# The f16 cast of the per-sample kernels on ScalarE, between VectorE's multiplication and subtractions

## The chip, the cores and the metric

The kernel runs on the 8 cores of one Trainium2 chip, the same program on each, with no exchange between cores. Every core computes all 64 channels of the first layer for all 32 images, and 8 of the 64 output channels of the second layer (which 8 is told by the order in which its inputs' channels are laid out). The metric is the device time of the slowest core in microseconds (us). TensorE (PE in the rows; PEld are its weight loads) multiplies matrices, VectorE (DVE), ScalarE (ACT) and GpSimd (POOL) work element by element, and SyncE (SP) issues the DMA transfers. Each engine runs its own instructions in the order of the program; they wait for each other by semaphores that only count upwards.

## The reference

Two residual layers on `x` of shape (32, 64, 56, 56), float32:

```python
def _L0_conv_ref(x, fc1_w, fc2_w, fc2_b, cog_weight, weight):
    pooled = x.mean(axis=(2, 3))
    h = jax.nn.relu(pooled @ fc1_w.T)
    kern = (h @ fc2_w.T + fc2_b).reshape(B, C, CH)
    cw = jnp.einsum('bct,otij->bocij', kern, cog_weight)
    dyn_w = jax.nn.sigmoid(cw) * weight[None]
    ...  # 3x3 convolution of each image with its own dyn_w

def _L1_conv_ref(...):
    om = conv3x3(x, w_off) + b_off
    dy, dx, m = om[:, :9], om[:, 9:18], jax.nn.sigmoid(om[:, 18:])
    ...  # bilinear sampling of x at (row + dy, column + dx) for each of 9 taps, times m,
    ...  # sum with w over taps and channels, + b, batch norm, gamma, beta, relu

x = x + _L0_conv_ref(_gn(x), ...)
x = x + _L1_conv_ref(_gn(x), ...)
```

`_gn` is a group norm with 32 groups. The change lies in `dyn_w`, the per-sample kernels of the first layer.

## The kernel before

**Pairs, bands, slots.** The images go through in 16 pairs (q), an image in each half of the 128 partitions; a picture of 56 rows is cut into 7 bands (b) of 8 rows; a band's work is written in 8 slots (h). The main loop runs over steps q from -3 to 15 and bands 0 to 6, and every engine walks the same loop with its own instructions. In one step, work for different pairs stands side by side: pair q is sampled and weighed (second layer), pair q+1 is normalized for the second layer, pair q+2 is convolved (first layer), and for pair q+3 statistics are taken and per-sample kernels are made.

**The per-sample kernels of pair q+3.** In bands 4 and 5 TensorE multiplies out `cw` in four halves (L467), and ScalarE turns each into `sig` by a sigmoid (L706, slots 3 and 4). In band 5 for the first image and band 6 for the second, VectorE multiplies `sig` with the weights (the gate, L951, at the end of slot 0) and in slot 3 splits the product (`dyn_split`): a cast to f16 into `dw`, part 0 (L958), then three subtractions that leave the remainder in part 1 (L965). The convolutions of that pair, a step later, read both parts.

**Sampling.** For every band TensorE spreads the offsets of the next band over the image columns, two taps at a time, into one bank `Db` (L563, spread 0 to 4 in slots 1, 2, 3, 4, 7). ScalarE takes the absolute value out of the bank (column distance, L794) and makes a tent of it (L802) in the same slots. A spread waits until the distance before it has been read out. In slot 2 ScalarE also makes the row distance (L786), for which VectorE's row tents (L1030, slot 1) wait. In each slot TensorE samples (L586), VectorE weighs what was sampled (L1044), and after each second slot sums it (L1053). TensorE may be at most two row pairs ahead of VectorE. The rest of TensorE's row is the offset convolution (L525), the projection (L540) and the first layer's convolution (L494).

**What stands near the change.** ScalarE writes the f16 parts of the normalized pictures, `b_high` (L740), in slots 3 and 6 of bands 2, 4, 5 and 6, and GpSimd subtracts behind it (`b_low`, L1259). VectorE's `offsets` (L1007, L1012) stand in slot 4, right behind `dyn_split` in slot 3.

Of the kernel before, what the change touches and what calls it, by code (L numbers as in the profile page):

```python
# [10 lines left out]
ACT = mybir.ActivationFunctionType  # L11
# [11 lines left out]
BANDS = H // BAND  # L23
# [74 lines left out]
NORM2_AT, B_HIGH_AT = 0, (3, 6)  # L98
SIGMOID_AT = (3, 4)
GATE_AT, SPLIT_AT = 0, 3  # L100
SMALL_AT = (2, 4)
KERNELS_AT = 2
SCALE_AT = 4
# [24 lines left out]
def build(nc, x, fc1t, fc2t, fc2b, cogt, w0t, wofft, boff, w1t, bias1, gamma, beta,  # L128
          ident_d, grp_d, sel_d, sel_all_d, ramp_d, rows_d, mix_d, tap_rows_d, image_rows_d, out):
    with ExitStack() as ctx:  # L130
        def sb(name, shape, dt=F32):
            return ctx.enter_context(nc.sbuf_tensor(name, shape, dt))
# [4 lines left out]
        def sem(name):  # L137
            return ctx.enter_context(nc.semaphore(name))
# [42 lines left out]
        sig = sb("sig", [128, 2, TAPS * C])  # L181
        dw = sb("dw", [128, 2, 2, 2, TAPS * C], F16)
# [47 lines left out]
        s = {n: sem(n) for n in names.split()}  # L230
# [6 lines left out]
        def steps():  # L237

            for q in range(-3, PAIRS):
                for b in range(BANDS):
                    g = BANDS * q + b
                    yield q, b, *(g + d if 0 <= g + d < PAIRS * BANDS else None for d in (1, 2))

        def is_pair(q):
            return 0 <= q < PAIRS
# [5 lines left out]
        def norm1_out(q, c):  # L253

            return xn2 if q == 0 and c % 2 else xn1

        def gn1_bank(q):


            return Vs[1] if q in (1, 2) else Cv  # L260
# [4 lines left out]
        def z_groups(g):  # L265
            b = g % BANDS
            return range(z_need(b - 1) if b else 0, z_need(b))
# [159 lines left out]
        def _(pe):  # L427
# [176 lines left out]
            for q, b, g1, g2 in steps():  # L604
# [3 lines left out]
                for h in range(2 * RPS):  # L608
# [11 lines left out]

                    if b == 0 and is_pair(q + 1) and h in SMALL_AT:
                        (gn2_mean if h == SMALL_AT[0] else gn2_var)(q + 1)
                    if b == 2 and is_pair(q + 3) and h in SMALL_AT:
                        (gn1_mean if h == SMALL_AT[0] else gn1_var)(q + 3)
                    if b == 3 and is_pair(q + 3) and h in SMALL_AT:
                        (hidden if h == SMALL_AT[0] else kernels)(q + 3)
                    if b in (4, 5) and is_pair(q + 3) and h in SMALL_AT:
# [67 lines left out]
        def _(act):  # L695
            f = nc.scalar.activation
# [5 lines left out]
            def sigmoids(q, j):  # L702
                if j == 0 and q:
                    act.wait_ge(s["dw_lo"], 2 * q)
                act.wait_ge(s["cw_pe"], 4 * q + j + 1)
                f(sig[:, j // 2, (j % 2) * HC:(j % 2 + 1) * HC], gn1_bank(q)[:, 0:HC], ACT.Sigmoid).then_inc(s["sig_a"], 1)  # L706

            def norm1(q, c):
                i = CHUNKS * q + c
                act.wait_ge(s["gn1_v"], 7 * q + 5)  # L710
                if q or c >= 2:
                    act.wait_ge(s["a_lo"], 2 * (i if q else i - 1))
                f(norm1_out(q, c)[:, :], xa[:, q % 3, c * CPX:(c + 1) * CPX], ACT.Identity, scale=sc1[:, :],
                  bias=bi1[:, :]).then_inc(s["nrm1"], 1)
# [42 lines left out]
            def offset_high(g):  # L757
                act.wait_ge(s["omx_v"], g + 1)
                if g >= 2:
                    act.wait_ge(s["d_pe"], len(TAP_PAIRS) * (g - 1))  # L760
                for i in range(2):
                    at = slice(64 * i, 64 * i + 64)
                    f(oh[at, g % 2, i, :], omx[at, :], ACT.Copy).then_inc(s["oh_a"], 1)  # L763

            def projected(q, j):
                n = ZGROUPS * q + j
                act.wait_ge(s["z_pe"], n + 1)
                if n == 0:
                    act.wait_ge(s["zeroed_p"], 4)
                if q:  # L770
                    act.wait_ge(s["v_pe"], 2 * RPS * (BANDS * (q - 1) + min(BANDS - 1, (ZG * j + ZG + 2) // BAND) + 1))
                at = ZPAD + ZG * j
                f(z[:, :, :, at:at + ZG].rearrange("p k o r -> p (k o) r"),
                  Zp[:, 0:ZG * KO].rearrange("p (r m) -> p m r", r=ZG), ACT.Copy,
                  scale=1.0 / WSCALE2).then_inc(s["z_a"], 1)
# [8 lines left out]
            def row_distance(g):  # L784
                act.wait_ge(s["rel_v"], g + 1)
                f(flat(rel), flat(rel), ACT.Abs).then_inc(s["abs_a"], 1)  # L786

            def column_distance(g, j):
                d = len(TAP_PAIRS) * g + j
                n = GPX * len(TAP_PAIRS[j])  # L790
                act.wait_ge(s["d_pe"], d + 1)
                if d >= 3:
                    act.wait_ge(s["xw_a"], d - 2)
                f(dist[:, d % 3, :, :].rearrange("p a n -> p (a n)")[:, 0:n], Db[:, 0:n], ACT.Abs).then_inc(s["dist_a"], 1)  # L794

            def column_tents(g, j):
                d = len(TAP_PAIRS) * g + j
                first, n = TAP_PAIRS[j][0], len(TAP_PAIRS[j])
                act.wait_ge(s["dist_a"], d + 1)
                if j == 0 and g >= 2:  # L800
                    act.wait_ge(s["v_pe"], 2 * RPS * (g - 1))
                f(xw[:, g % 2, first:first + n, :], dist[:, d % 3, 0:n, :], ACT.Relu, scale=-1.0, bias=1.0)\  # L802
                    .then_inc(s["xw_a"], 1)
# [8 lines left out]
            for q, b, g1, g2 in steps():  # L812
                if (q, b) == (-1, 0):
                    act.wait_ge(s["const_ld"], 16 * NCONST)
                first, second = ((q + n[b][0], n[b][1]) if b in n and is_pair(q + n[b][0]) else None
                                 for n in (NORM1, NORM2))
                for h in range(2 * RPS):
                    if h == OFFSET_HIGH_AT and g2 is not None:
                        offset_high(g2)
                    if h in SIGMOID_AT and is_pair(q + 3) and b in (4, 5):  # L820
                        sigmoids(q + 3, 2 * (b - 4) + SIGMOID_AT.index(h))
                    if g1 is not None:
                        if h in DIST_AT:
                            column_distance(g1, DIST_AT[h])
                            column_tents(g1, DIST_AT[h])
                        if h == ROW_DIST_AT:
                            row_distance(g1)
                        if h in Z_OUT_AT:
                            for j in z_groups(g1)[Z_OUT_AT.index(h):Z_OUT_AT.index(h) + 1]:
                                projected(g1 // BANDS, j)  # L830
                    if h == 3:
                        if b == 0 and is_pair(q + 1):
                            gn2_sd(q + 1)
                        if b == 2 and is_pair(q + 3):
                            gn1_sd(q + 3)
                    if second:
                        if h == NORM2_AT:
                            norm2(*second)
                        if h in B_HIGH_AT:
                            b_high(*second, B_HIGH_AT.index(h))  # L840
                    if first:
                        if h == NORM1_AT:
                            norm1(*first)
                        if h in A_HIGH_AT:
                            a_high(*first, A_HIGH_AT.index(h))
                if g2 is not None:
                    masks(g2)
                if is_pair(q - 1) and b == 1:
                    result(q - 1)
# [34 lines left out]
        def _(dve):  # L884
            v = nc.vector
# [67 lines left out]

            def dyn_split(q, i):
                dve.wait_ge(s["gate_v"], 2 * q + i + 1)
                if q >= 2:
                    dve.wait_ge(s["cv_pe"], BANDS * (q - 1))
                v.tensor_copy(dw[:, q % 2, i, 0, :], sig[:, i, :]).then_inc(s["dw_hi"], 1)  # L958
                dve.wait_ge(s["dw_hi"], 2 * q + i + 1)

                third = TAPS * C // 3
                lo = 64 * i
                for at, to, frm in ((slice(0, 128), 2, 2), (slice(lo, lo + 64), 0, 0), (slice(64 - lo, 128 - lo), 0, 1)):
                    frm = slice(third * frm, third * (frm + 1))
                    last = v.tensor_tensor(dw[at, q % 2, i, 1, third * to:third * (to + 1)], sig[at, i, frm],  # L965
                                           dw[at, q % 2, i, 0, frm], ALU.subtract)
                last.then_inc(s["dw_lo"], 1)
# [377 lines left out]
```

## Time and profile before

| | |
|---|---|
| median of 3 runs | 1786.46 us (1766.69 to 1790.67) |
| profiled execution | 1780.6 us |
| its span, core 0 (slowest) | 1778.8 us |
| spans of the 8 cores | 1738.8 to 1778.8 us |
| busy on core 0 | PE 89%, DVE 84%, ACT 73%, POOL 39% |

The profile is that of core 0. A row of its timeline gives the start in us from the span's start, the time in us to the end of the last of the instructions that it merges, engine, line, operation, what is written and read with partitions x elements, the count, and in brackets the engine's idle time before it and what ended that. "Issue" stands for idle time in which the engine waited for nothing that the profile shows. A step lasts some 100 to 110 us. In step 6, to which most rows belong, band 5 begins at about 827 us and band 6 at 841 us.

### The profile page before, as it was taken

How to read it: one execution, taken by the hardware profiler on the slowest of the kernel's cores; microseconds unless marked ns; L12 is line 12 of the kernel's file. 1: busy time of each engine (PE TensorE's matmuls, PEld its weight loads, DVE VectorE, ACT ScalarE, POOL GpSimd, SP SyncE). 2: the span in 40 equal slices, each digit the busy share in tenths (PEclk: the TensorE clock that was granted, in tenths of full speed). 3: DMA queues.
4: the chain of work that ended last, by engine and by line, in shares of the span. 5: the costliest groups of instructions: out<-in, count | busy, mean ns of one | idle time of the engine just before them, and what ended most of it. 6: DMA issues, size and time to landing. Idle time of an engine off the chain costs nothing. (4 is left out here: it accounts for less than half of the span.)

```text
span 1778.8 us, 111771 instructions; the slowest of 8 cores (1738.8 to 1778.8 us)
## 1 busy us (share of the span) xinstructions
PE 1587.4 (89%) x50342; PEld 1127.5 (63%) x50342; DVE 1501.1 (84%) x2743; ACT 1306.1 (73%) x2280; POOL 699.3 (39%) x601
## 2 busy tenths in 40 slices
PE   4879999899899999989898999999999999988873
PEld 2447676666666666666666666666666667666653
DVE  5549898889898898988888988899989888888875
ACT  4377687788777887777777777788788778667653
POOL 6263344335433443433443344344434444323310
PEclk9777889999999999999999999999999999999985
DMA  5142232322323232322323223232322322221122
GB/s 161 36 112 83 60 96 65 100 55 81 93 66 94 67 102 61 92 76 69 89 65 99 54 76 95 60 100 63 107 56 78 96 65 73 69 50 57 48 75 91
DMA packets 113401, 139.41 MB, mean 78 GB/s; under 512 B 27345, under 2 KB 101521, under 8 KB 110869
## 3 DMA queue, kind: packets, MB, share of 16 engines
q1 hardware_dynamic: 112917, 132.19, 26.8%
q8 instruction: 398, 6.52, 1.6%
q14 instruction: 86, 0.70, 0.1%
HBM read 30.27 MB, written 44.96 MB: 42 GB/s over the span
## 5 line engine op out<-in xcount | busy, mean ns | idle before, releaser
L586 PE MATMUL Vs<-z,xw 32*56 32x48 f32 x32256 | 648.4, 218 | 68.6 <-issue 55.8
L586 PEld LDWEIGHTS Vs<-z,xw 32*56 32x56 f32 x32256 | 528.5, 131 | 269.7 <-issue 222.2
L1044 DVE TENSOR_TENSOR prod<-Vs,wy 120x432 f32<-120x432 f32 x896 | 508.1, 598 | 83.2 <-PE Vs L586 81.7
L1053 DVE TENSOR_REDUCE yp<-prod 120x16 f32<-120x864 f32 x448 | 471.0, 1051 | 11.6
L794 ACT ACTIVATE dist<-Db 128x448 f32<-128x448 f32 (+1 forms) x560 | 279.5, 499 | 189.4 <-PE Db L563 186.1
L494 PE MATMUL Cv<-asp,dw 128*64 128x448 f16 x2520 | 356.8, 375 | 16.0 <-DVE xa L974 4.2
L802 ACT ACTIVATE xw<-dist 128x448 f32<-128x448 f32 (+1 forms) x560 | 302.3, 540 | 17.8
L1259 POOL TENSOR_TENSOR bsp<-xn,bsp 64x896 f16<-64x896 f32 x128 | 233.0, 1820 | 203.6 <-ACT bsp L740 203.4
L1277 POOL TENSOR_TENSOR wy<-wy,mask 120x432 f32<-120x432 f32 x112 | 106.3, 949 | 408.1 <-issue 257.3
L1248 POOL TENSOR_TENSOR asp<-xn,asp 64x784 f16<-64x784 f32 x128 | 207.5, 1621 | 133.9 <-ACT asp L734 127.8
L525 PE MATMUL Ob<-bsp,woff 128*32 128x224 f16 x5376 | 231.1, 270 | 29.4 <-issue 27.8
L1269 POOL TENSOR_TENSOR oh<-omx,oh 64x224 f16<-64x224 f32 x224 | 135.8, 606 | 287.0 <-ACT oh L763 273.4
L563 PE MATMUL Db<-oh,sel 128*64 128x224 f16 x2016 | 206.8, 275 | 10.3 <-POOL oh L1269 8.3
L494 PEld LDWEIGHTS Cv<-asp,dw 128*64 128x64 f16 x2520 | 143.8, 112 | 109.2 <-issue 29.1
L525 PEld LDWEIGHTS Ob<-bsp,woff 128*32 128x32 f16 x5376 | 133.0, 96 | 56.5 <-issue 36.5
L740 ACT ACTIVATE bsp<-xa,bi,sc 64x896 f16<-64x896 f32 x128 | 144.3, 1128 | 1.7
L763 ACT ACTIVATE oh<-omx 64x224 f16<-64x224 f32 x224 | 86.7, 387 | 64.9 <-DVE omx L1012 60.7
L734 ACT ACTIVATE asp<-xa,bi,sc 64x784 f16<-64x784 f32 x128 | 132.1, 1032 | 1.7
L494 PE MATMUL Cv<-awin,dw 128*64 128x448 f16 x630 | 123.1, 375 | 0.0
L563 PEld LDWEIGHTS Db<-oh,sel 128*64 128x64 f16 x2016 | 79.8, 111 | 64.6 <-issue 36.6
L525 PE MATMUL Ob<-bwin,woff 128*32 128x224 f16 x1344 | 95.4, 268 | 1.3 <-issue 1.3
L540 PE MATMUL Zp<-w,bsp 128*64 128x72 f16 x3584 | 86.8, 203 | 5.6 <-issue 5.6
(134 smaller groups left out, 1611.9 us busy)
## 6 DMA issues: line engine op xcount, KB each, us to landing
bwin<-bsp SPq DMA_DIRECT2D x448, 66.0 KB, 2.3
awin<-asp SPq DMA_DIRECT2D x448, 58.0 KB, 2.1
xa<-in_x SPq DMA_DIRECT2D x16, 1568.0 KB, 8.0
x<-xn SPq DMA_DIRECT2D x64, 392.0 KB, 3.5
offsets<-om SPq DMA_DIRECT2D x112, 112.0 KB
x_own<-xa SPq DMA_DIRECT2D x128, 24.5 KB
xa<-x_own SPq DMA_DIRECT2D x4, 784.0 KB, 9.6
out<-last_mem SPq DMA_DIRECT2D x8, 392.0 KB, 4.0
```

The costliest lines, as they stand in the source:

```text
L494: last = mm(bank[64 * i:64 * i + 64, 0:BPX], dw[:, q % 2, i, part, k * C:(k + 1) * C], pixels, start=(k + part == 0), stop=(k == TAPS - 1 ...
L525: last = mm(Ob[at:at + 32, 0:GPX], woff2[:, i, k, :] if paired else woff[:, k, part, :], pixels, start=(k + part == 0), stop=(k == TAPS - ...
L563: last = mm(Db[64 * i:64 * i + 64, GPX * n:GPX * n + GPX], sel[:, k, :], oh[:, g % 2, i, :], start=True, stop=True)
L586: last = mm(dst.rearrange("p (o k r) -> p o k r", o=OWN, k=TAPS)[:, :, k, :], xw[at:at + BC, g % 2, k, PXB * rp:PXB * rp + PXB], z[at:at + ...
L740: f(bsp[lo:lo + 64, img, 1 + c * CROWS:1 + (c + 1) * CROWS, 1:1 + 2 * BC].rearrange("p r (b w) -> p r b w", b=2), two_blocks(xa[lo:lo + 64 ...
L794: f(dist[:, d % 3, :, :].rearrange("p a n -> p (a n)")[:, 0:n], Db[:, 0:n], ACT.Abs).then_inc(s["dist_a"], 1)
L802: f(xw[:, g % 2, first:first + n, :], dist[:, d % 3, 0:n, :], ACT.Relu, scale=-1.0, bias=1.0)\
L1044: v.tensor_tensor(prod[:, n % 2, i, :, :], Vs[u % 4][0:PXP, 0:m * OWN].rearrange("p (o m) -> p o m", o=OWN), wy[:, g % 2, 2 * rp + i, :, : ...
L1053: v.tensor_reduce(yp[:, q % 2, RPS * b + rp, :, :], prod[:, n % 2, :, :, :], AX.X, ALU.add)\
L1248: gp.tensor_tensor(asp[64 - lo:128 - lo, img, at, 1:1 + W], norm1_out(q, c)[lo:lo + 64, :].rearrange("p (r w) -> p r w", w=W), asp[lo:lo + ...
L1259: gp.tensor_tensor(bsp[64 - lo:128 - lo, img, at, 1:1 + 2 * BC].rearrange("p r (b w) -> p r b w", b=2), two_blocks(xn2[lo:lo + 64, :]), bs ...
L1269: gp.tensor_tensor(oh[64 - lo:128 - lo, g % 2, i, :], omx[lo:lo + 64, :], oh[lo:lo + 64, g % 2, i, :], ALU.subtract).then_inc(s["oh_lo"], 1)
```

## The change

ScalarE casts `sig` to f16 in place of VectorE. The cast stands in ScalarE's row in slot 2 of bands 5 and 6, ahead of column distance 1, and waits for VectorE's gate of the same band; the wait for the older convolution goes along with it. VectorE's three subtractions stay in slot 3 and wait for ScalarE's cast. The number of casts (32) and their operands stay as they were. The function on ScalarE is a copy; the number of table loads is the same, 63.

```diff
+CAST_AT = 2
...
+            def dyn_high(q, i):
+                act.wait_ge(s["gate_v"], 2 * q + i + 1)
+                if q >= 2:
+                    act.wait_ge(s["cv_pe"], BANDS * (q - 1))
+                f(dw[:, q % 2, i, 0, :], sig[:, i, :], ACT.Copy).then_inc(s["dw_hi"], 1)
...
                     if h in SIGMOID_AT and is_pair(q + 3) and b in (4, 5):
                         sigmoids(q + 3, 2 * (b - 4) + SIGMOID_AT.index(h))
+                    if h == CAST_AT and is_pair(q + 3) and b in (5, 6):
+                        dyn_high(q + 3, b - 5)
                     if g1 is not None:
                         if h in DIST_AT:
                             column_distance(g1, DIST_AT[h])
...
             def dyn_split(q, i):
                 dve.wait_ge(s["gate_v"], 2 * q + i + 1)
-                if q >= 2:
-                    dve.wait_ge(s["cv_pe"], BANDS * (q - 1))
-                v.tensor_copy(dw[:, q % 2, i, 0, :], sig[:, i, :]).then_inc(s["dw_hi"], 1)
                 dve.wait_ge(s["dw_hi"], 2 * q + i + 1)
```

ScalarE's row in band 5 of step 6 before, from the tent of slot 1 on (`dist` are column distances, `xw` their tents, `rel` the row distance, `sig` a sigmoid, `bsp` is `b_high`):

```order
L802 ACTIVATE xw<-dist 128x448
L794 ACTIVATE dist<-Db 128x448
L802 ACTIVATE xw<-dist 128x448
L786 ACTIVATE rel<-rel 120x432
L706 ACTIVATE sig<-Cv 128x288
L794 ACTIVATE dist<-Db 128x448
L802 ACTIVATE xw<-dist 128x448
L740 ACTIVATE bsp<-xa,bi,sc 64x14x64
```

The same place after the change (line numbers behind the new function are higher by 7):

```order
L809 ACTIVATE xw<-dist 128x448
L713 ACTIVATE dw<-sig 128x576
L801 ACTIVATE dist<-Db 128x448
L809 ACTIVATE xw<-dist 128x448
L793 ACTIVATE rel<-rel 120x432
L707 ACTIVATE sig<-Cv 128x288
L801 ACTIVATE dist<-Db 128x448
L809 ACTIVATE xw<-dist 128x448
L747 ACTIVATE bsp<-xa,bi,sc 64x14x64
```

The cast stands between the tent of slot 1 and the distance of slot 2. In band 6 it stands in the same place, with the copy of a projected group (`z`, L773 before) as its neighbour ahead.

VectorE's row in band 5 before, from the gate on (`prod` is weighing, `wy` the row tents, `yp` a sum, `om` and `omx` the offsets):

```order
L951 SCALAR_TENSOR_TENSOR sig<-sig,w 128x576
L1044 TENSOR_TENSOR prod<-Vs,wy 120x432
L1030 TENSOR_SCALAR wy<-rel 120x432
L1053 TENSOR_REDUCE yp<-prod 120x16
L1044 TENSOR_TENSOR prod<-Vs,wy 120x432 x2
L1053 TENSOR_REDUCE yp<-prod 120x16
L958 CAST dw<-sig 128x576
L965 TENSOR_TENSOR dw<-sig,dw 128x192
L965 TENSOR_TENSOR dw<-sig,dw 64x192 x2
L1007 SCALAR_TENSOR_TENSOR om<-Ob,ramp 128x224
```

And after the change:

```order
L960 SCALAR_TENSOR_TENSOR sig<-sig,w 128x576
L1050 TENSOR_TENSOR prod<-Vs,wy 120x432
L1036 TENSOR_SCALAR wy<-rel 120x432
L1059 TENSOR_REDUCE yp<-prod 120x16
L1050 TENSOR_TENSOR prod<-Vs,wy 120x432 x2
L1059 TENSOR_REDUCE yp<-prod 120x16
L971 TENSOR_TENSOR dw<-sig,dw 128x192
L971 TENSOR_TENSOR dw<-sig,dw 64x192 x2
L1013 SCALAR_TENSOR_TENSOR om<-Ob,ramp 128x224
```

Of VectorE's row only the cast is gone; the gate and the subtractions keep their places.

## Rows read from the trace of the kernel before

**Rows 1.** the page: span of the slowest core, then busy time of each engine
```profile
span 1778.8 us, 111771 instructions; the slowest of 8 cores (1738.8 to 1778.8 us)
...
PE 1587.4 (89%) x50342; PEld 1127.5 (63%) x50342; DVE 1501.1 (84%) x2743; ACT 1306.1 (73%) x2280; POOL 699.3 (39%) x601
```

**Rows 2.** waits of VectorE and of TensorE: total us, times, longest
```profile
DVE prod L1044 <- PE Vs L586: 81.7, 83, 4.1
...
PE Vs L586 <- issue: 55.8, 58, 4.3
```

**Rows 3.** timeline, band 5 of step 6: start, us, engine, line, operation [idle before]
```profile
828.89 0.58 ACT L802 ACTIVATE xw<-dist 128x448 f32<-128x448 f32 x1
...
829.37 0.53 ACT L794 ACTIVATE dist<-Db 128x448 f32<-128x448 f32 x1
...
830.12 0.75 DVE L951 SCALAR_TENSOR_TENSOR sig<-sig,w 128x576 f32<-128x576 f32 x1
...
830.97 0.38 PE L563 MATMUL Db<-oh,sel 128*64 128x224 f16 x4
...
831.30 0.38 DVE L1030 TENSOR_SCALAR wy<-rel 120x432 f32<-120x432 f32 x1
...
832.45 1.12 ACT L740 ACTIVATE bsp<-xa,bi,sc 64x896 f16<-64x896 f32 x1
...
833.71 1.81 POOL L1259 TENSOR_TENSOR bsp<-xn,bsp 64x896 f16<-64x896 f32 x1 [0.95 <-ACT bsp L740]
...
834.67 1.17 DVE L958 CAST dw<-sig 128x576 f16<-128x576 f32 x1
```

**Rows 4.** timeline, band 6 of step 6
```profile
842.99 0.63 ACT L773 ACTIVATE z<-Zp 128x504 f32<-128x504 f32 x1
...
843.51 0.53 ACT L794 ACTIVATE dist<-Db 128x448 f32<-128x448 f32 x1
...
844.18 0.75 DVE L951 SCALAR_TENSOR_TENSOR sig<-sig,w 128x576 f32<-128x576 f32 x1
...
844.28 0.38 PE L563 MATMUL Db<-oh,sel 128*64 128x224 f16 x4
...
845.36 0.38 DVE L1030 TENSOR_SCALAR wy<-rel 120x432 f32<-120x432 f32 x1
...
847.43 0.27 PE L525 MATMUL Ob<-bsp,woff 128*32 128x224 f16 x2 [0.92 <-issue]
...
848.73 0.73 DVE L958 CAST dw<-sig 128x576 f16<-128x576 f32 x1
```

**Rows 5.** instructions that write dw: duration ns min/median/max
```profile
L965 DVE TENSOR_TENSOR dw<-sig,dw x96: 343/355/1651, 26.0 to 1475.6; 64x192 f16<-64x192 f32 x64, 128x192 f16<-128x192 f32 x32
...
L958 DVE CAST dw<-sig x32: 451/932/1864, 25.5 to 1474.2; 128x576 f16<-128x576 f32 x32
```

**Rows 6.** timeline, step 2 band 5 and step 12 band 6
```profile
417.00 0.58 ACT L802 ACTIVATE xw<-dist 128x448 f32<-128x448 f32 x1
...
418.23 0.75 DVE L951 SCALAR_TENSOR_TENSOR sig<-sig,w 128x576 f32<-128x576 f32 x1
...
1468.36 0.63 ACT L773 ACTIVATE z<-Zp 128x504 f32<-128x504 f32 x1
...
1469.62 0.75 DVE L951 SCALAR_TENSOR_TENSOR sig<-sig,w 128x576 f32<-128x576 f32 x1
```

**Rows 7.** waits of TensorE from 844.5 to 868.0 us
```profile
PE Ob L525 <- issue: 4.7, 3, 2.8
```

**Rows 8.** the page, DMA queue: packets, MB, share of 16 engines
```profile
q8 instruction: 398, 6.52, 1.6%
```

**Rows 9.** busy us by stretch, TensorE's granted clock, DMA share
```profile
840.00:854.00 14.00, 12.25 (x460) 8.89 (x456) 13.09 (x24) 11.70 (x19) 5.57 (x6) 1.00 0.29 81
854.00:866.00 12.00, 9.12 (x317) 6.46 (x309) 9.16 (x18) 7.24 (x12) 5.34 (x5) 1.00 0.50 163
...
868.00:871.40 3.40, 3.40 (x56) 2.10 (x54) 2.94 (x6) 3.30 (x6) 0.31 (x1) 0.50 0.30 81
```

## The prediction

> **What bounds the kernel now.** I read the page first: core 0, the slowest, takes 1778.8 us, TensorE is busy 89% of it and VectorE 84% [rows 1]. Two engines this full take turns, so I asked the waits of each. VectorE's largest wait is for the sampling matmuls, 81.7 us; TensorE's largest is 55.8 us of "issue", in which it waits for nothing that the profile shows [rows 2]. So TensorE leads and VectorE follows it. The reader should then see where in a step that is true, and read the timeline of bands 5 and 6 of step 6, where the per-sample kernels of pair 9 are gated and split [rows 3, 4]. There both engines work without a pause worth naming, and ScalarE runs ahead of VectorE: it makes column distances and row distances for the next band, while VectorE still weighs this one. That lead is what the change touches.
>
> **Removed.** VectorE loses 32 casts. They take 451 to 1864 ns, median 932 [rows 5]; 26 of them lie in steps 0 to 12, where sampling runs. Taken off a VectorE that bounds everything, that is 26 x 0.93 = 24 us. But the cast's length is mostly a wait of its own: in band 5 it starts at 834.67 and ends at 835.84, 0.32 us after GpSimd's subtraction of 1.81 us that began at 833.71 [rows 3]. What comes behind it can inherit this wait, see below.
>
> **Added.** ScalarE gets the cast in slot 2, ahead of column distance 1. Its own price has no row. Nearest on ScalarE are 128x448 in 0.58 us (the tent L802) and 64x896 in 1.12 us (L740) [rows 3]; by elements a 576-wide one lies at 0.73, and I take 0.7. The ends, 0.58 and 1.12, move 26 casts by -3 and +11 us before any cover.
>
> The Trainium skill, in "ScalarE: Activation LUTs", section "What ACT_TABLE_LOAD costs", gives 186 ns + 0.833 ns per element for an instruction with immediate scale and bias, 0.67 us here; by it the sum would be 1 us lower over all casts. No row has this operation.
>
> The larger part of the price is the new wait. The cast may start only when VectorE's gate (L951) has ended. In band 5 ScalarE is done with slot 1 at 829.47 (828.89 + 0.58) and the gate ends at 830.87 (830.12 + 0.75): 1.4 us early. In band 6 it is 843.62 against 844.93: 1.3 us. The first and the last of the 22 bands of steps 2 to 12 show 417.58 against 418.98, and 1468.99 against 1470.37 [rows 6], so I take 1.4 us; ScalarE takes its instructions in order, so all that follows in its row waits too. With 0.7 for the cast and 0.1 for handing over, column distance 1 comes 2.2 us later.
>
> Queued behind the cast are column distance 1, its tent, the row distance (L786) and in band 5 a sigmoid. Two engines wait for them.
>
> *TensorE* may not make spread 2 (L563) before column distance 1 has emptied the bank. In band 5 that distance would end at 832.1 instead of 829.90 and the spread stands at 830.97 [rows 3]: TensorE stalls about 1.2 us. In band 6 the spread starts at 844.28, 0.24 us after the distance's end [rows 4], with next to no slack, and TensorE loses the whole difference. By then VectorE's gate is 1.45 us late (next part) and TensorE only 1.2 to 1.3, so the distance ends at about 847.6 and the spread, due at 845.5, stalls 2.1 us. Sum: 3.3 us a step.
>
> *VectorE* needs the row distance for the row tents (L1030), in its slot 1. They stand at 831.30 and would start at 833.2, 1.9 us late: one slot of ScalarE's is earlier in VectorE's row than the wait it now depends on. VectorE gets back the cast, 1.17 us in band 5 and 0.73 in band 6 [rows 3, 4]. But the subtractions (L965) now stand where the cast stood. GpSimd's subtraction follows ScalarE's L740 and moves by about 1.95 us with it (2.2 less a pause of ScalarE ahead of the sigmoid), to 835.66 - 837.47; the first subtraction would begin at 836.6 and fall into it. That subtractions wait there is seen in their own row, 355 ns in the median and 1651 at most [rows 5]. So 0.75 of the 1.17 us is paid again; VectorE ends band 5 about 1.45 us late. In band 6 its tents, at 845.36 before [rows 4], come 3.3 us late, it gains 0.73 and pays about 0.45 to the same wait, GpSimd's subtraction having moved along: some 3 us.
>
> **What covers it.** TensorE's stall lies ahead of other idle time of its own: from 844.5 to 868.0 us it waits three times for "issue" at the offset convolution alone, 4.7 us in all and 2.8 at a stroke [rows 7]. These waits look like instructions that have not arrived: the instruction queue q8 brings 398 packets of 6.52 MB [rows 8], 16.4 KB each, and TensorE's 2 x 50342 instructions [rows 1] make 253 a packet. While TensorE stands still for ScalarE the next packet goes on loading. So an earlier stall can use up a later "issue" wait. I take it that the 2.1 us of band 6 are covered, since 0.92 us at 847.43 [rows 4] and more soon after lie directly behind them, and that the 1.2 us of band 5, with dense work behind, are not. VectorE's 3 us are covered in the same place, because in band 0 it waits for TensorE as long as the pause there lasts. Bounds: nothing covered, 3.3 us a step; all covered, 0.
>
> **The sum.** Eleven steps (2 to 12) x 1.25 us = 14 us; steps 0 and 1, where the first sampled bands are not yet in the later rhythm, 2 us together; the three pairs before sampling starts 0 (their casts were on the path to the first convolutions, and swap 0.5 us on VectorE for 0.7 and a handover). Together +16 us on the profiled execution's 1780.6: **1797 us**, +0.9%. That execution stands 0.3% below the median of the three runs, 1786.46; I keep to its time.
>
> **The rivals.**
>
> *The whole stall stays.* If a packet of instructions is asked for only as the program gets there, a stall moves the request as well and covers nothing. Then it is 3.3 x 11 = 36 us, 4 for steps 0 and 1, and 4 for a cast dearer than 0.7: 44 us, 1825 us, +2.5%. For it: TensorE shows no idle time in the dense rows of band 5 [rows 3] that could cover anything there. Against it: the largest "issue" wait comes in band 0, in a stretch with twice the DMA share, 0.50 against 0.29 [rows 9], so it looks like a slow arrival and not like a late request.
>
> The Trainium skill, in "Runtime: NRT & Kernel Launch", section "Instruction fetch mechanics", says that an engine's next block of instructions is fetched during the present one and the cost of crossing a block is mostly hidden; by that rule there would be no later wait to use up, and the time would be this rival's 1825 us. The 55.8 us of "issue" speak against taking it so here.
>
> *Not slower.* ScalarE is the emptiest of the three engines in this loop, and VectorE is relieved. If the lead over the gate shrinks by itself, because VectorE with 24 us less work keeps up, the wait of 1.4 us vanishes and VectorE's 24 us count in part. It decides at the lead: under 0.3 us of lateness at the gate nothing stalls TensorE in band 5 (its slack is 1.07 less the 0.8 of cast and handover). Then 1757 to 1781 us. Against it: the relief comes in slot 3, behind the gate, and the lead is made before it; the first and the last of 22 bands show the same 1.4 us.
>
> The Trainium skill, in "Perfetto Trace Analysis", section "Optimizing Scalar/DVE Operations", advises to offload work that either engine can do to ScalarE where VectorE is saturated; by that rule the time would be this rival's 1757 us. VectorE's 84% [rows 1] fit the rule's condition, the order of the two engines does not.
>
> *The clock falls too.* From 868.0 to 871.4, right after the pause of 2.8 us, the granted clock is 0.50, that is 1.2 GHz in place of 2.4 [rows 9]. If the new pause of 2.1 us in band 6 brings the same in each step, 3.4 us at half speed cost up to 1.7 us more: 11 x 1.7 = 19 us over the forecast, 1816, and 1840 with the stall uncovered. Against it: the stretch with the pause of 0.92 us at 847.43 has its clock at 1.00 [rows 4, 9], and a covered pause in band 0 may spare a fall there.
>
> **How the numbers follow.** Partly covered, 1784 to 1812 us: 0.50. Whole stall, about 1825: 0.20. Not slower, 1757 to 1781: 0.18. Clock as well, 1812 to 1840: 0.12. A measurement of this kernel tells about 2%, 36 us, from no change. Slower by more than that are four fifths of the second case and two thirds of the last, 0.24; faster only the far end of the third, 0.02; within 2% the rest, 0.74. The range of 8 in 10 leaves out a tenth on either side: 1770 to 1828 us; the likeliest case alone is 1784 to 1812.
>
> **What the profile afterwards would show.** Right: the new cast takes 0.65 to 0.75 us, and ScalarE is idle 1.3 to 1.6 us before it, released by VectorE's gate, some 22 times; spread L563 has a new wait for ScalarE's distance in bands 5 and 6; the tents L1030 wait for the row distance about 2 us; the first subtraction is often over 1 us long; TensorE's "issue" waits in bands 6 and 0 are shorter by about 2 us a step. Wrong: no idle time ahead of the cast (then the lead was not what I read), or "issue" waits as long as before (then the first rival), or more stretches at 1.2 GHz (then the last).

## The result, and the profile after

The median of three runs is 1814.45 us (1809.56 to 1823.43) against 1786.46 before; the ratio to the kernel before is 1.024 [1.020, 1.029]. The ratio goes by undisturbed runs alone, so it says more (2.4% is about 43 us) than the medians (28): in the rounds of the experiments the kernel before had medians of 1772.8 to 1776.6 us. The change is slower, clear of the interval; whether by more than 2% the interval leaves open. The profiled execution took 1809.56 us, its slowest core is 5.

The page after, span and busy time (answers [rows 1]):

```profile
span 1807.8 us, 111803 instructions; the slowest of 8 cores (1787.9 to 1807.8 us)
...
PE 1588.1 (88%) x50342; PEld 1127.4 (62%) x50342; DVE 1494.0 (83%) x2711; ACT 1324.9 (73%) x2312; POOL 699.0 (39%) x601
```

VectorE has 32 instructions less, ScalarE 32 more, and neither share moved by more than a point. What moved are the waits. Of the kernel before, one wait more, that of VectorE's tents for the row distance (total us, times, longest):

```profile
DVE wy L1030 <- ACT rel L786: 29.5, 43, 3.1
```

The waits after, in the same columns (answers [rows 2]):

```profile
DVE prod L1050 <- PE Vs L587: 94.6, 90, 4.4
DVE wy L1036 <- ACT rel L793: 67.6, 58, 3.5
...
PE Vs L587 <- issue: 54.4, 66, 4.0
...
ACT dw L713 <- DVE sig L960: 39.7, 30, 3.0
PE Db L564 <- ACT dist L801: 34.3, 26, 2.2
...
DVE dw L971 <- ACT dw L713: 4.5, 5, 1.2
```

Three are new or much longer: ScalarE's cast (L713) for VectorE's gate, TensorE's spread (L564) for ScalarE's distance, 26 times as there are sampled bands with a cast, and VectorE's tents for ScalarE. TensorE's "issue" wait is as long as before.

The timeline of step 6, bands 5 and 6, columns as in [rows 3, 4], which these rows answer:

```profile
837.76 0.75 DVE L960 SCALAR_TENSOR_TENSOR sig<-sig,w 128x576 f32<-128x576 f32 x1
838.54 0.68 ACT L713 ACTIVATE dw<-sig 128x576 f16<-128x576 f32 x1 [1.44 <-DVE sig L960]
839.13 0.53 ACT L801 ACTIVATE dist<-Db 128x448 f32<-128x448 f32 x1
...
839.71 0.38 PE L564 MATMUL Db<-oh,sel 128*64 128x224 f16 x4 [1.03 <-ACT dist L801]
...
840.75 0.39 DVE L1036 TENSOR_SCALAR wy<-rel 120x432 f32<-120x432 f32 x1 [1.72 <-ACT rel L793]
...
842.02 1.19 PE L587 MATMUL Vs<-z,xw 32*56 32x48 f32 x40
843.13 1.12 PE L526 MATMUL Ob<-bsp,woff 128*32 128x224 f16 x20
...
857.32 0.68 ACT L713 ACTIVATE dw<-sig 128x576 f16<-128x576 f32 x1 [0.83 <-DVE sig L960]
...
858.49 0.38 PE L564 MATMUL Db<-oh,sel 128*64 128x224 f16 x4 [1.42 <-ACT dist L801]
```

The chain is the one forecast: gate, cast, distance, spread, with 1.44 us of ScalarE waiting and 1.03 of TensorE. The reader should then look at the sampling at 842.02: 40 matmuls take 1.19 us. In band 5 of step 5 of the same profile, in a stretch (741.5 to 743.0) with the granted clock at 1.00, the same 40 take 0.73:

```profile
741.94 0.73 PE L587 MATMUL Vs<-z,xw 32*56 32x48 f32 x40
```

Busy us by stretch, then TensorE's granted clock, DMA share and GB/s (answers [rows 9]); the second group of rows cuts band 5 of step 6, 834.87 to 853.64, into pieces:

```profile
729.90:745.86 15.96, 14.70 (x418) 9.84 (x416) 13.60 (x24) 10.82 (x20) 5.52 (x5) 0.89 0.23 67
...
834.87:853.64 18.77, 17.64 (x418) 11.48 (x417) 13.59 (x24) 10.74 (x21) 6.05 (x6) 0.73 0.22 62
853.64:867.94 14.30, 12.88 (x471) 9.37 (x469) 12.41 (x23) 12.10 (x21) 4.45 (x3) 1.00 0.20 61
```

```profile
834.87:839.70 4.83, 3.73 (x136) 2.51 (x134) 4.12 (x8) 2.26 (x6) 0.27 (x1) 1.00 0.28 66
...
842.00:850.00 8.00, 8.00 (x152) 5.07 (x152) 6.60 (x12) 4.42 (x8) 3.73 (x3) 0.50 0.18 48
```

Soon after the pause of 1.03 us the granted clock is 0.50, 1.2 GHz, and TensorE is busy all through those 8 us. In the kernel before, the whole of band 5 of step 6 ran at 1.00 in 13.54 us:

```profile
827.23:840.77 13.54, 13.46 (x418) 9.12 (x416) 13.30 (x24) 10.31 (x20) 5.85 (x6) 1.00 0.29 81
```

The table takes the same reading over steps 2 to 12 and all 8 cores of a kernel's profile, which is one execution, in us a step: the length of a band (first sampling matmul to that of the next band), the half-clock time in it (granted clock 0.50), and the pause of TensorE ahead of spread 2. It holds the experiments of the next section too.

| kernel | ratio to before | spread 2 pause, b5, b6 | b5 length, half clock | b6 | b0 | whole step |
|---|---|---|---|---|---|---|
| before | 1 | 0.03, 0 | 13.65, 0.04 | 14.24, 0.19 | 16.70, 2.68 | 102.80 |
| changed | 1.024 [1.020, 1.029] | 1.01, 1.64 | 16.01, 3.49 | 15.30, 1.51 | 16.58, 2.33 | 106.05 |
| wait_only | 1.026 [1.018, 1.034] | 0.43, 2.03 | 14.86, 0.31 | 17.12, 4.03 | 16.74, 2.72 | 106.69 |
| cast_only | 1.001 [0.998, 1.004] | 0, 0.39 | 13.60, 0 | 14.53, 0.16 | 16.43, 2.44 | 102.53 |
| late | 0.998 [0.995, 1.001] | 0.03, 0 | 13.61, 0.04 | 14.43, 0.31 | 16.26, 2.06 | 102.26 |
| late_again | 0.997 [0.995, 0.999] | 0.03, 0 | 13.57, 0 | 14.38, 0.31 | 16.47, 2.33 | 102.53 |
| late4 | 0.998 [0.996, 1.000] | 0.03, 0 | 13.68, 0 | 14.13, 0 | 16.93, 2.87 | 102.92 |
| nocast | 1.003 [1.000, 1.006] | 0.03, 0 | 13.65, 0.04 | 14.29, 0.16 | 16.67, 2.64 | 102.71 |
| img0 | 1.020 [1.017, 1.023] | 0.99, 0 | 15.78, 2.91 | 14.33, 0.43 | 16.79, 2.87 | 104.94 |
| img1 | 1.008 [1.005, 1.011] | 0.03, 1.81 | 13.66, 0.08 | 15.51, 1.63 | 17.03, 3.14 | 104.29 |
| fill2 | 1.009 [1.006, 1.012] | 0.26, 1.38 | 14.58, 0 | 15.29, 0 | 16.03, 1.16 | 103.90 |
| fill_before | 1.000 [0.997, 1.003] | 0, 0 | 14.25, 0.08 | 14.73, 0.19 | 15.61, 1.32 | 102.60 |
| spread_behind | 1.015 [1.012, 1.019] | 0.42, 1.35 | 15.18, 1.32 | 15.31, 0.81 | 16.82, 2.48 | 105.46 |

So the change costs 3.25 us a step, all of it in bands 5 and 6 (+2.36 and +1.06; the other five together -0.17). TensorE's idle time rose from 0.22 to 1.19 us in band 5 and from 0.86 to 1.72 in band 6: 1.83 us. The other 1.6 us of the two bands' 3.42 are busy time, where it did the same work more slowly. My theory after the result: ScalarE's wait in order makes TensorE pause, and the pause costs twice, once by its length and once by the clock behind it. The rivals: it is ScalarE's added work, or VectorE's late tents, and the clock is a bystander.

### The profile page after: what moved, and what is told of

Same layout as the page of the kernel before. It is cut to its first block and busy times, and to the rows that moved or that the text cites. A ratio compares the mean times of both kernels' runs of the same rounds, so it can differ in the third digit from the quotient of the medians.

```text
span 1807.8 us, 111803 instructions; the slowest of 8 cores (1787.9 to 1807.8 us)
## 1 busy us (share of the span) xinstructions
PE 1588.1 (88%) x50342; PEld 1127.4 (62%) x50342; DVE 1494.0 (83%) x2711; ACT 1324.9 (73%) x2312; POOL 699.0 (39%) x601
## 5 line engine op out<-in xcount | busy, mean ns | idle before, releaser
L587 PE MATMUL Vs<-z,xw 32*56 32x48 f32 x32256 | 648.3, 218 | 70.6 <-issue 54.4
L495 PE MATMUL Cv<-asp,dw 128*64 128x448 f16 x2520 | 350.9, 370 | 13.8 <-DVE dw L971 3.3
L526 PE MATMUL Ob<-bsp,woff 128*32 128x224 f16 x5376 | 234.8, 274 | 20.3 <-issue 18.7
L564 PE MATMUL Db<-oh,sel 128*64 128x224 f16 x2016 | 208.6, 276 | 49.3 <-ACT dist L801 34.3
L564 PEld LDWEIGHTS Db<-oh,sel 128*64 128x64 f16 x2016 | 80.5, 111 | 107.2 <-ACT dist L801 53.9
L1036 DVE TENSOR_SCALAR wy<-rel 120x432 f32<-120x432 f32 x112 | 42.8, 382 | 69.4 <-ACT rel L793 67.6
```

The lines of the kernel that those rows point to most:

```text
L495: last = mm(bank[64 * i:64 * i + 64, 0:BPX], dw[:, q % 2, i, part, k * C:(k + 1) * C], pixels, start=(k + part == 0), stop=(k == TAPS - 1 ...
L526: last = mm(Ob[at:at + 32, 0:GPX], woff2[:, i, k, :] if paired else woff[:, k, part, :], pixels, start=(k + part == 0), stop=(k == TAPS - ...
L564: last = mm(Db[64 * i:64 * i + 64, GPX * n:GPX * n + GPX], sel[:, k, :], oh[:, g % 2, i, :], start=True, stop=True)
L587: last = mm(dst.rearrange("p (o k r) -> p o k r", o=OWN, k=TAPS)[:, :, k, :], xw[at:at + BC, g % 2, k, PXB * rp:PXB * rp + PXB], z[at:at + ...
```

## The experiments

### Which half of the edit costs: the wait or the work

The kernel before, with the wait alone (ScalarE waits, VectorE casts):

```diff
+                    if h == 2 and is_pair(q + 3) and b in (5, 6):
+                        act.wait_ge(s["gate_v"], 2 * (q + 3) + b - 4)
                     if g1 is not None:
                         if h in DIST_AT:
```

> The kernel before, with the wait alone: ScalarE waits for the gate in slot 2 of bands 5 and 6 where the changed kernel casts, and the cast stays with VectorE. Wait theory: column distance 1 is late by about 1.4 us where it was 2.1 in the changed kernel, spread 2 stalls 0.3 us in band 5 and 0.7 to 1.3 in band 6, and a stall of 0.3 us should leave the granted clock at 1.00, so the loss is well under the changed kernel's 3.25 us a step: 0.7 to 1.6 us, ratio 1.004 to 1.012. Load theory: the wait alone costs nothing, ratio within 0.003 of 1.

And with the work alone (VectorE casts as well):

```diff
+        spare = sb("spare", [128, TAPS * C], F16)
...
+                    if h == 2 and is_pair(q + 3) and b in (5, 6):
+                        f(spare[:, :], w0[:, :], ACT.Copy)
```

> The kernel before, with the load alone: ScalarE casts a tile of constants of the same size into a spare tile in slot 2 of bands 5 and 6 and waits for nothing, and VectorE's cast stays. The spare cast's result is used nowhere. Load theory: ScalarE's column distance is 0.68 us late and the time rises as in the changed kernel, ratio over 1.010. Wait theory: spread 2 has 1.0 us to spare in band 5 and about 0.1 in band 6, so band 5 loses nothing and band 6 at most 0.6 us a step, ratio 0.999 to 1.005.

The wait alone gives 1.026, as much as the whole change; the work alone 1.001. ScalarE's 0.67 us twice a step are free within that interval (0.998 to 1.004): in band 5 spread 2 does not pause; in band 6 it pauses 0.39 us and the band is 0.29 longer, but the whole step is not (102.53 against 102.80). That half came out as the wait theory had it. The size of the wait did not: I had expected 1.004 to 1.012. The timeline of wait_only shows why (bands 5 and 6 of its step 6, columns as above):

```profile
842.86 0.75 DVE L953 SCALAR_TENSOR_TENSOR sig<-sig,w 128x576 f32<-128x576 f32 x1
843.65 0.54 ACT L794 ACTIVATE dist<-Db 128x448 f32<-128x448 f32 x1 [1.44 <-DVE sig L953]
...
845.28 0.39 DVE L1032 TENSOR_SCALAR wy<-rel 120x432 f32<-120x432 f32 x1 [1.15 <-ACT rel L786]
...
859.69 0.75 DVE L953 SCALAR_TENSOR_TENSOR sig<-sig,w 128x576 f32<-128x576 f32 x1
860.47 0.54 ACT L794 ACTIVATE dist<-Db 128x448 f32<-128x448 f32 x1 [2.82 <-DVE sig L953]
...
861.07 0.38 PE L563 MATMUL Db<-oh,sel 128*64 128x224 f16 x4 [2.19 <-ACT dist L794]
```

In band 5 VectorE itself loses 1.15 us at its tents, so in band 6 its gate starts 4.66 us behind the band's start (mean), where it was 3.38 before, and ScalarE, waiting for that gate, stands 2.59 us in the mean and 2.82 here. The engine that is waited for is made late by the one that waits. In the changed kernel, where VectorE has no cast, its gate in band 6 starts at 3.15 and the loop does not close. That VectorE's relief did this is argued, not shown by itself, as TensorE's band 5 is also longer there (16.01 us against 14.86), which puts the start of band 6 later. In fill2, below, VectorE is relieved too and band 5 takes 14.58 us; the gate of band 6 starts at 3.65. So most of the difference goes with the relief, some with the longer band.

### The same offload without the wait

The changed kernel, with ScalarE's cast behind the slot's distances instead of ahead of them:

```diff
-                    if h == CAST_AT and is_pair(q + 3) and b in (5, 6):
-                        dyn_high(q + 3, b - 5)
...
                         if h == ROW_DIST_AT:
                             row_distance(g1)
+                    if h == CAST_AT and is_pair(q + 3) and b in (5, 6):
+                        dyn_high(q + 3, b - 5)
+                    if g1 is not None:
                         if h in Z_OUT_AT:
```

> The changed kernel with the cast moved, on ScalarE, from ahead of the slot's column distances to behind its row distance, still in slot 2. Wait theory (what the change costs is ScalarE standing in order at the gate for 1.4 us with the column distance behind it): by the time ScalarE has done that slot's distances and tents the gate is done, the cast waits for nothing or some tenths of a us, TensorE's spread 2 in bands 5 and 6 no longer waits for a distance (1.0 and 1.4 to 2.2 us each in the changed kernel), half-clock time in bands 5 and 6 returns from 3.5 and 1.5 us a step to under 0.5, and the time is that of the kernel before or a little less: ratio 0.990 to 1.003. Load theory (ScalarE's extra 0.68 us, or VectorE's subtractions waiting for another engine's cast, costs the time wherever it stands): ratio stays over 1.010.

> The same kernel as in the run late (ScalarE's cast behind the slot's distances), a second time, to see whether its ratio of 0.998 with an interval of 0.995 to 1.001 is a gain or none. If the offload gains anything once it waits for nothing: 0.994 to 0.999 again. If not: 0.999 to 1.003.

The loss is gone: 0.998, and 0.997 the second time, with an interval that ends at 0.999. The waits of the cast in the run late, and the lengths in ns (least, median, most) of the instructions that write `dw`:

```profile
ACT dw L713 <- DVE sig L961: 7.7, 4, 3.0
```

```profile
L972 DVE TENSOR_TENSOR dw<-sig,dw x96: 340/355/1704, 27.1 to 1456.1; 64x192 f16<-64x192 f32 x64, 128x192 f16<-128x192 f32 x32
...
L713 ACT ACTIVATE dw<-sig x32: 667/669/684, 26.4 to 1450.8; 128x576 f16<-128x576 f32 x32
```

Four waits in place of 30 are left, and spread 2 does not pause. With the cast on ScalarE in both kernels, only its place in ScalarE's row differs; so the place was the fault. The row of L972 shows what VectorE gains: its first subtraction is up to 1704 ns long (1.47 us in the mean in band 5, 1.28 in band 6, against 0.36 before), so the wait for GpSimd that the cast used to bear is paid there. In bands 5 and 6 of steps 2 to 12 on all 8 cores, 176 cases, it ends 0.21 or 0.22 us after an instruction of GpSimd's that it overlaps; in the kernel before, the cast is over 0.6 us long in 174 of the 176 and ends 0.31 or 0.32 us after GpSimd's instruction in each of these.

Is there anything to gain at all? In one kernel VectorE's cast is left out from the third pair on and given to nobody, so that part of the result is not computed; in the other, the kernel late with the subtractions in slot 4, past GpSimd's.

```diff
                 if q >= 2:
                     dve.wait_ge(s["cv_pe"], BANDS * (q - 1))
-                v.tensor_copy(dw[:, q % 2, i, 0, :], sig[:, i, :]).then_inc(s["dw_hi"], 1)
-                dve.wait_ge(s["dw_hi"], 2 * q + i + 1)
+                else:
+                    v.tensor_copy(dw[:, q % 2, i, 0, :], sig[:, i, :]).then_inc(s["dw_hi"], 1)
+                dve.wait_ge(s["dw_hi"], 2 * min(q, 1) + i + 1)
```

> The kernel before with VectorE's cast taken out of all pairs but the first two, and given to nobody: the high halves of the later pairs' kernels stay those of the first two, so this part of the computation is left out, while the subtractions and all else remain. It shows the most that the cast's absence from VectorE can bring, without ScalarE in the way. If VectorE's cast bounds anything: its 0.45 to 1.2 us twice a step come off the step, ratio 0.981 to 0.993. If the first subtraction inherits the wait that made the cast long (1.1 us where the cast had 1.2) and TensorE, not VectorE, sets the step: ratio 0.996 to 1.003.

```diff
-GATE_AT, SPLIT_AT = 0, 3
+GATE_AT, SPLIT_AT = 0, 4
```

> The changed kernel with ScalarE's cast behind the slot's distances (as in the run late) and VectorE's subtractions in slot 4 in place of 3. If the first subtraction's 1.3 to 1.5 us in the run late is the wait for GpSimd that the cast had in the kernel before, and a later slot is past it, the first subtraction falls to about 0.4 us and VectorE has 1 us more twice a step. If VectorE sets the step anywhere in bands 5 or 6: ratio 0.988 to 0.996 to the kernel before. If TensorE sets it: 0.996 to 1.002, as the run late.

Without the cast 1.003 [1.000, 1.006]: nothing gained. But there the first subtraction inherits the wait for GpSimd (1.09 us in band 5 and 0.85 in band 6, against 0.36), so VectorE's net relief is only some 0.7 us a step. In late4 the subtractions are short, as their lengths show, and none of the 176 overlaps an instruction of GpSimd's:

```profile
L972 DVE TENSOR_TENSOR dw<-sig,dw x96: 339/351/359, 27.2 to 1469.1; 64x192 f16<-64x192 f32 x64, 128x192 f16<-128x192 f32 x32
```

VectorE then has a us more twice a step, and the time is 0.998 again. TensorE sets the pace in these bands and VectorE's spare time stays spare.

### One image at a time

The cast of one image on ScalarE (as in the change), that of the other back on VectorE (img0; img1 has `b == 6` and `i == 0` in these places):

```diff
-                    if h == CAST_AT and is_pair(q + 3) and b in (5, 6):
+                    if h == CAST_AT and is_pair(q + 3) and b == 5:
...
+                if i == 1:
+                    if q >= 2:
+                        dve.wait_ge(s["cv_pe"], BANDS * (q - 1))
+                    v.tensor_copy(dw[:, q % 2, i, 0, :], sig[:, i, :]).then_inc(s["dw_hi"], 1)
                 dve.wait_ge(s["dw_hi"], 2 * q + i + 1)
```

> The changed kernel with the cast of the pair's image 0 (band 5) on ScalarE and that of image 1 (band 6) back on VectorE. By the steps of the two traces band 5 lost 2.36 us a step and band 6 1.06. If each cast does its own damage: ratio 1.013 to 1.021, with half-clock time of 3.5 us a step in band 5 and under 0.5 in band 6. If the delay is handed on (VectorE, 1.7 us late at band 5's column tents, is late at band 6's gate), band 6 shows a loss without a cast on ScalarE: its gate starts over 3.8 us behind the band's start, where it was 3.4 before, but nothing of ScalarE's distances waits for that gate, so the loss there is under 0.3 us.

> The changed kernel with the cast of image 1 (band 6) on ScalarE and that of image 0 (band 5) back on VectorE. If each cast does its own damage: band 5 as before the change (13.65 us), band 6 about 15.3, ratio 1.006 to 1.012. If band 6's damage was made smaller by band 5's (a TensorE that is late there gives VectorE and ScalarE time), it is larger alone: spread 2 stalls by about 2 us, the granted clock falls in band 6 as it did in band 5, band 6 over 16 us, ratio 1.013 to 1.020.

1.020 and 1.008: each cast does its own damage, in its own band and by the table's size, and together they make 2.8% where the change has 2.4, about what the intervals allow. Nothing was handed on in img0 (band 6's gate starts at 3.23 us). Most of the loss comes from band 5, which the forecast had as the smaller of the two stalls (1.2 us against 2.1), and there the clock falls more (2.91 us at half clock in band 5 of img0, 1.63 in band 6 of img1).

### Stall or clock

The changed kernel with products that nobody reads, so that TensorE works through its pause while the wait stays:

```diff
+FILL = (12, 16)
...
+            def filler(q, b, g, n):
+                u = 2 * (RPS * (BANDS * q + b) + 1)
+                for m in range(n):
+                    blk, i = m % 2, m // 2 % 2
+                    dst = Vs[(u + i) % 4][64 * blk:64 * blk + PXB, 0:TAPS * SPAN * OWN]
+                    mm(dst.rearrange("p (o k) -> p o k", o=OWN)[:, :, 5 * SPAN:TAPS * SPAN], sel[:, m % TAPS, 0:PXB],
+                       oh[:, g % 2, i, 0:OWN * 4 * SPAN].rearrange("p (o k) -> p o k", o=OWN), start=True, stop=True)
...
+                    if h == 3 and b in (5, 6) and is_pair(q) and is_pair(q + 3):
+                        filler(q, b, g1, FILL[b - 5])
                     if g1 is not None and h in SPREAD_AT:
```

> The changed kernel, with products added that nobody reads: ahead of TensorE's spread 2 of the steps with a sample, 12 matmuls of 192 columns in band 5 and 16 in band 6, into columns of a sample's PSUM tile that the sample's second half overwrites right after. By their columns against the sample's matmuls (48 columns in 18 ns) I estimate 0.08 us each, so 0.9 and 1.2 us, a little less than the stalls (1.0 and 1.6 us). ScalarE's wait for the gate stays as it is, so spread 2 starts as late as before; TensorE only works meanwhile. Clock theory (of the 3.25 us a step that the change costs, some 1.6 are work at the granted clock of 0.50 behind the stalls): half-clock time in bands 5 and 6 falls from 3.5 and 1.5 us a step to under 1 each, the two bands come back by 1 to 2 us of 31.3, ratio to the kernel before 1.005 to 1.016. Stall theory (the lower clock lies beside other waits and costs nothing of its own): ratio stays 1.020 to 1.029, or more where the added products outlast a stall.

The same products in the kernel before, as a control:

> A control for the run with added products on the changed kernel: the same 12 and 16 products in the kernel before, where TensorE has no stall at that place in band 5 and 0 to 0.3 us in band 6. They should cost what they take (about 0.08 us each, 0.9 and 1.3 us a step), less what later waits of the step cover: bands 5 and 6 longer by 1.2 to 2.2 us, ratio 1.008 to 1.016. If added work of TensorE also lowers the half-clock time of band 0 (2.3 to 2.7 us a step without, 1.2 with it in the changed kernel), band 0 is shorter by 0.5 us here too; if it does not, that fall belonged to the changed kernel's timing.

Half-clock time in bands 5 and 6 falls to 0, and the ratio from 1.024 to 1.009. The timeline of fill2 in band 5 of its step 6:

```profile
823.42 0.68 ACT L724 ACTIVATE dw<-sig 128x576 f16<-128x576 f32 x1 [1.38 <-DVE sig L971]
...
823.54 0.68 PE L574 MATMUL Vs<-oh,sel 128*56 128x192 f16 x12
...
824.59 0.38 PE L565 MATMUL Db<-oh,sel 128*64 128x224 f16 x4 [0.36 <-ACT dist L812]
```

and its stretches, bands 5 and 6 of step 6, columns as above:

```profile
819.81:834.43 14.62, 14.00 (x431) 9.58 (x429) 12.72 (x23) 10.81 (x20) 5.52 (x5) 1.00 0.21 63
834.43:849.66 15.23, 13.84 (x486) 9.99 (x484) 13.30 (x24) 12.31 (x22) 4.88 (x4) 1.00 0.27 77
```

ScalarE still waits 1.38 us and spread 2 starts as late as in the changed kernel (4.73 us behind the band's start against 4.81), but the band runs at 1.00. In the control the products leave the time as it was: 1.000, where I had expected 1.008 to 1.016. They cost 1.1 us in bands 5 and 6, less than my 1.2 to 2.2, and band 0 is 1.1 us shorter. So of the change's 2.4%, about 1.6 (1.024 less 1.009; some 28 us) came back with the clock and 0.9 (some 15 us) is left with the pauses. The split is rough: of the 2.15 us a step that came back, 1.44 lie in bands 5 and 6 and 0.55 in band 0.

The trace of the changed kernel shows the same without added work. Band 5 comes 88 times in steps 2 to 12 of the 8 cores, with a pause ahead of spread 2 in each (1.01 us in the mean, 0.45 to 1.04). In 26 of them there is no half-clock time: the pause is 0.98 us in the mean and the band takes 14.63 us, 0.98 more than the mean before. In the other 62 the pause is 1.02 us and the band takes 16.59; the half-clock time begins between 0.5 us before and 1.9 us behind the start of spread 2. So the clock makes up 1.4 us (62 of 88 times 1.96) of the 2.36 that band 5 lost, the pause the rest, and nothing is left there for VectorE's tents, which waited 1.73 us in either group.

Last, the changed kernel with spread 2 behind the sample half of slot 3, which puts useful work into the pause:

```diff
+                    behind = h == 3 and b in (5, 6) and is_pair(q) and is_pair(q + 3)
-                    if g1 is not None and h in SPREAD_AT:
+                    if g1 is not None and h in SPREAD_AT and not behind:
                         spread(g1, SPREAD_AT[h])
                     if is_pair(q):
                         sample(q, b, h // 2, h % 2)
+                    if behind:
+                        spread(g1, SPREAD_AT[h])
```

> The changed kernel with TensorE's spread 2 of bands 5 and 6 behind the sample half of slot 3 in place of ahead of it, so that the stall's time has 0.6 us of the sample's own matmuls in it. ScalarE's wait stays. Stall theory and clock theory agree on the sign and differ in size: band 5's stall falls from 1.0 us to about 0.4 and band 6's from 1.6 to about 1.0. Without the clock that gives back 1.2 us of the 3.25 a step (ratio about 1.015); with band 5's granted clock at 1.00 again another 1 us or more (ratio 1.004 to 1.010). If VectorE's column tents, 1.7 us late, are what costs the time, moving TensorE's part gives nothing: ratio 1.020 or more.

1.015: VectorE's tents are as late as in the changed kernel (1.73 us of waiting in either), so what came back was not theirs. The run doesn't decide between the two others: the pause ahead of spread 2 in band 5 shrank to 0.42 us as expected, but TensorE's idle time in that band stayed at 1.2 us, so the pause was split and not filled; the half-clock time fell from 3.49 to 1.32.

## Why the prediction was wrong

The forecast was 1797 us in a range of 1770 to 1828, with 0.74 for no change that a measurement can tell. The time lies inside the range; the ratio, 1.020 to 1.029, says slower.

**What held.** The cast takes 0.68 us (0.7 taken). By the Trainium skill, "ScalarE: Activation LUTs", section "What ACT_TABLE_LOAD costs", I had estimated 0.67 us; the rows of L713, 667 to 684 ns, agree. ScalarE waits 1.41 us in band 5 in the mean (1.4) and 1.08 in band 6 (1.3). Spread 2 pauses 1.01 us and 1.64 us (1.2 and 2.1). The tents of band 5 are 1.82 us late (1.9). Those of band 6 are 1.52 us late against the band's start, where the forecast's 3.3 on the old time axis, with TensorE 1.2 to 1.3 late, makes about 2.0: VectorE is late at the gate, but TensorE, slowed in band 5, is later (its band 6 starts 2.36 us late), so behind the band's start the gate comes at 3.15 us and not past the 3.38 of before. The first subtraction inherits the wait for GpSimd (1.13 us in band 5 against 0.36).

**The step that failed** is the clock's, the reason for giving "The clock falls too" only 0.12: "the stretch with the pause of 0.92 us at 847.43 has its clock at 1.00". The sum holds nothing for the clock, and the rival looks for its fall only behind the 2.1 us of band 6; from one pause that did not lower the clock I took it that the 1.2 us of band 5 would not. It falls in band 5 most of all, 3.49 us a step at 0.50 where it was 0.04, in 62 of 88 bands. Of the 3.25 us that a step lost, about 1.6 are the same work done more slowly. The rival's 19 us on top of the stall are of the order of what fill2 took back (some 28); its place was wrong, its chance too low. That its 1816 us lie near the median of 1814.45 is partly luck: it adds 35 us to an execution of 1780.6, where the ratio gives 43.

**The term that was mis-sized** is the cover. "I take it that the 2.1 us of band 6 are covered" and that band 0's "issue" waits take them up: the pause of 1.64 us raised band 6's idle time by 0.86, so about half was covered, within band 6; band 0's idle time is 2.28 us a step against 2.24, so nothing was covered there. In band 5 nothing was, as forecast. TensorE's idle time rose by 1.83 us a step where 1.25 stood in the sum. What fill2 leaves, 0.9% or some 15 us, is about the 16 us of the forecast, which priced a kernel whose clock stays up; that is a match of the totals and not of the terms, as the forecast had band 6 covered and band 5 not, while in fill2 band 5's pause is filled and band 6's stands at 1.38 us.

The rival "The whole stall stays" erred the other way: half of band 6's pause was covered. Its sign did appear: the "issue" waits are as long as before (54.4 us against 55.8), so no pause used them up. What these waits are, no run shows. By the Trainium skill, "Runtime: NRT & Kernel Launch", section "Instruction fetch mechanics", the cost of crossing a block of instructions is mostly hidden. Band 0, where no wait was used up, fits that; the 54.4 us of "issue" do not, if they are waits for instructions.

"Not slower" was right that VectorE's relief exists, and wrong about its worth: in nocast and late4 it is worth nothing that the intervals show (1.003 and 0.998). By the Trainium skill, "Perfetto Trace Analysis", section "Optimizing Scalar/DVE Operations", moving some work to ScalarE may make sense where VectorE is saturated. With VectorE at 84% busy the move as made cost 2.4%, and the best place for it gained 0.2 to 0.3% at best (late, late_again), so here the measurement does not bear it out; VectorE, busy as it was, did not set the pace.

## What to carry to other kernels

Before you move an instruction to an engine with idle time, look at what stands behind it in that engine's row and at when its input is ready: the price of this move came not from 0.68 us of work but from 1.4 us of waiting in order, and a place a few instructions later in the same slot made it free. A pause of TensorE is to be priced by its length and by the granted clock in the stretch behind it; look at several pauses of the trace before you say that one of that length leaves the clock alone. And ask first what removing the work altogether would give: here it gave nothing, so no place for it could have gained much.

## What the runs showed that I had not expected

- The length of a pause alone does not tell whether the clock falls. Of the 88 bands 5 of the changed kernel, 62 have half-clock time and 26 have none, with mean pauses of 1.02 and 0.98 us. In us a step: 1.01 in band 5 of the changed kernel with 3.49 at 0.50; 1.64 in band 6 with 1.51; 1.38 in band 6 of fill2 with 0; 0.42 in band 5 of spread_behind with 1.32, and 0.43 there in wait_only with 0.31. What else decides was not settled.
- Products that nobody reads cost nothing on balance in the kernel before (1.000): bands 5 and 6 are 1.1 us longer, and band 0 behind them is 1.1 us shorter, with 1.32 us at half clock in place of 2.68. Fill2 shows the same fall in band 0 (1.16). Why work one and two bands earlier helps there stays open.
- Products of 192 columns take about 0.05 us each here (12 make band 5's spread 2 start 0.6 us later in the control), where I had estimated 0.08 from the sample's narrower ones.
